# Cross scores of the chunked attention in two matmuls a head, and an earlier split of x in the second layer's attention

## The chip, the cores and the metric

One core of a Trainium2 chip runs the whole program. The metric is the device time of one execution in microseconds. The kernel before was timed in three runs; a run varies by some 0.1% around their median.

## The reference

Four transformer layers, each an attention and a feed-forward part, both with a residual sum and a layer norm after it, over x of 32 batches x 256 tokens x 128 channels in float32. Two of the eight parts are touched.

The **second layer's attention** is an ordinary causal one with 16 heads of 64 channels:

```python
q, k, v = (jnp.einsum('ntc,hdc->nhtd', x_q, w) for w in (w_q, w_k, w_v))
a = where(causal, einsum('nhtd,nhsd->nhts', q, k) / 8, -inf)
y = einsum('nhts,nhsd->nthd', softmax(a), v) @ w_o
```

The **fourth layer's attention** is chunked, with 8 heads of 128 channels and chunks of 64 tokens, so that a batch has four chunks. Within a chunk it is a causal softmax. Across chunks it is linear, with a state that each chunk multiplies by its decay `gamma`:

```python
q, k = rms_norm(q) * qk_gain, rms_norm(k)
y_in = softmax(mask(q_n k_n^T / sqrt(128))) v_n        # inside chunk n
yc = q_n @ state                                       # across chunks
state = state * gamma_n + k_n^T v_n
```

For four chunks the linear part is the same as unmasked scores of chunk n's queries against all keys of chunks 0 to n-1, each block times the product of the decays of the chunks between them. These are the cross scores. There are six blocks of 64 x 64 a head: keys of chunk 0 with queries of chunks 1, 2 and 3, keys of chunk 1 with queries of chunks 2 and 3, and keys of chunk 2 with queries of chunk 3. Blocks of neighbouring chunks need no decay.

## The kernel before

x stays in SBUF (`model_x`, channels on partitions, tokens in the free dimension) through all stages, which run one after the other. Each stage is a program per engine, written out by hand; the engines meet through semaphores (`hold` is a wait for a count). Weights and x are used as pairs of fp32r values, a high part and the rest, so that a projection is three matmul passes; products of two computed values are plain fp32 matmuls, which the profile shows as two instructions each.

**Second layer's attention, `wide_attention` (tiles `l1a_...`).** A step is one pair of heads of one batch; a period is the eight steps of one batch. In step s of period i, TensorE does `project_qk(n+2)` (L257), in step 5 of a period `project_out` of the batch before (L318), `turn` (transposes of probabilities, L279), in steps 4 to 7 one quarter of `project_v` for the next batch (L269), `score(n)` (L288) and `weigh_v(n-4)` (L304). ScalarE copies the projections (`take_qk`, `take_v`), takes the exponentials (`exponent`, L346) and half the transposed probabilities. VectorE's slot is, in this order, `find_top`, `take_o`, in step 5 `add_out`, `copy_second`, `invert`, and in step 3 `split_x(i+1)` (L385), which writes the high part of the next batch's x. GpSimd's slot is `normalise` (L442) and, in step 3, `low_x(i+1)` (L435), which writes the rest and counts up `xs_ready`. Both have two buffers, by the parity of the batch. The first who waits for `xs_ready` in a period is the first `project_v` (L271), in step 4. `SLOTS` (L234) starts at -6, so that the first batch's split, in slot -5, falls inside.

**Fourth layer's attention, `chunked_attention` (tiles `l3a_...`).** A slot is one batch in each of three phases. TensorE does, for batch i-2, `turn_probs` (L1144) for both halves of the tokens; then, mixed, `project_qk` of batch i, `weigh_v` of batch i-2 and `turn_qk` of batch i-1; then `project_v(i, 0)`, the two `score` of batch i-1 (scores inside the chunks), `project_v(i, 1)` and four `cross` of batch i-1 (L1124), one for each pair of heads p. `cross` writes one PSUM bank, 256 columns a head. Its first matmul takes keys 0 to 127 with queries 128 to 255 (L1136), the second keys of chunk 0 with queries of chunk 1 (L1138), the third keys of chunk 2 with queries of chunk 3 (L1140); the last two fill only partitions 0 to 63. Banks are `X_BANK = (1, 2, 0, 1)`, so p = 3 writes the bank of p = 0 again, and must wait:

```python
                elif p < 3:
                    hold(pe, c_ready, 2 * b + p)
                else:
                    hold(pe, xd_ready, PAIRS * b + 1)
                    hold(pe, xc_ready, PAIRS * b + 1)
```

VectorE empties the blocks that need a decay (`take_far`, L1353, counts `xd_ready`), ScalarE the two blocks of neighbouring chunks in partitions 0 to 63 (`take_near`, L1253, after `take_far` of the same pair, counts `xc_ready`). VectorE's order in a slot's last part is two `centre`, two `sum_probs`, two `invert`, `take_far` 0 and 1, two `scale_probs` (L1348), `take_far` 2 and 3. ScalarE's is two `exponent`, `take_v(i, 1)`, `take_root` (L1248, with the load of another function table ahead of it), four `take_near`. `turn_probs` waits for the scaled probabilities and for `take_far` and `take_near` of p = 2 (first half) and p = 3 (second half), since it uses their banks.

Of the kernel before, what the change touches and what calls it, by code (L numbers as in the profile page):

```python
# [12 lines left out]
P = 128  # L13
BATCHES, SEQ = 32, 256
# [94 lines left out]
def layer_norm(nc, layer, c, src, dst, eps=0):  # L109
# [3 lines left out]

    SLOTS, CHUNKS = 4, 8
    with ExitStack() as stack:
        k = Scope(nc, stack, layer)
        centred = [k.bank(f"centred{i}") for i in range(SLOTS)]
        var = [k.bank(f"var{i}") for i in range(SLOTS)]
        sq = k.sb("sq", [P, SLOTS, UNIT])
        rstd = k.sb("rstd", [P, TOKENS])  # L120
# [11 lines left out]
        def _(pe):  # L132
            def step(i, s):
                n, p = SLOTS * i + s, (s - 1) % SLOTS
                if live(n, UNITS):
                    hold(pe, copied, n - SLOTS + 1)
                    nc.tensor.matmul(centred[s][:, :], c.centre[:, :], tokens(src, n),  # L137
# [38 lines left out]
def wide_attention(nc, layer, c, x, w):  # L176
# [3 lines left out]
    PAIRS, STEPS = 8, 8 * BATCHES  # L180
    T_LAG, PV_LAG = 3, 4
# [3 lines left out]
    with ExitStack() as stack:  # L185
# [45 lines left out]
             "xs_high", "xs_ready", "qk_done", "qk_ready", "s_done", "top_ready", "exp_ready", "inv_ready", "probs_ready",  # L231
             "t_done", "pt0_ready", "pt1_ready", "pv_done", "o_ready", "v_done", "v_ready", "y_done", "y_ready"))
        block = stack.enter_context(k.block())
        SLOTS = range(-6, STEPS + PAIRS + PV_LAG)  # L234
        PASSES = ((0, 0), (0, 1), (1, 0))

        V_STEPS, OUT_STEP = (4, 5, 6, 7), 5
# [4 lines left out]
        def live_batch(i):  # L242
            return 0 <= i < BATCHES
# [139 lines left out]
        @block.vector  # L383
        def _(dve):
            def split_x(j):  # L385
                hold(dve, v_done, 4 * (j - 1))
                hold(dve, qk_done, 8 * (j - 1))
                nc.vector.tensor_scalar(xs[j % 2][0][:, :], x[:, j * SEQ:(j + 1) * SEQ], 1.0, None, ALU.mult).then_inc(xs_high, 1)

            def find_top(n):  # L390
                banks = scores[n % 2][:, :].rearrange("p (h t) -> p h t", t=BANK)
                hold(dve, s_done, n + 1)
                hold(dve, exp_ready, 2 * (n - 1))
                nc.vector.tensor_reduce(top[n % 2][:, 0, :], banks[:, :, 0:HALF], AX.X, ALU.max, negate=True)
                nc.vector.tensor_reduce(top[n % 2][:, 1, :], banks[:, :, HALF:3 * HALF], AX.X, ALU.max,  # L395
                                        negate=True).then_inc(top_ready, 1)

            def invert(n):
                hold(dve, exp_ready, 2 * (n + 1))
                hold(dve, probs_ready, n - 1)  # L400
                nc.vector.reciprocal(inv[n % 2][:, :, :], total[n % 2][:, :, :]).then_inc(inv_ready, 1)  # L401

            def copy_second(m):
                hold(dve, t_done, 2 * m + 2)
                hold(dve, pv_done, m - TURNED + 1)
                nc.vector.tensor_copy(probs_t[m % TURNED][:, 1, :], b_t[1][:, 0:3 * HALF]).then_inc(pt1_ready, 1)  # L406

            def take_o(m):
                hold(dve, pv_done, m + 1)
                hold(dve, y_done, m // 8 - 1)  # L410
                nc.vector.tensor_copy(ot[m // 8 % 2][:, m % 8, :], b_o[:, 0:SEQ]).then_inc(o_ready, 1)  # L411

            def add_out(i):
                hold(dve, y_done, i + 1)
                xb = x[:, i * SEQ:(i + 1) * SEQ]
                nc.vector.tensor_tensor(xb, b_o[:, 0:SEQ], xb, ALU.add).then_inc(y_ready, 1)

            for n in SLOTS:
                i, s = n // 8, n % 8
                if live_step(n - 1):  # L420
                    find_top(n - 1)
                if live_step(n - 1 - PV_LAG):
                    take_o(n - 1 - PV_LAG)
                if s == OUT_STEP and live_batch(i - 1):
                    add_out(i - 1)
                if live_step(n - T_LAG):
                    copy_second(n - T_LAG)
                if live_step(n - 1):
                    invert(n - 1)
                if s == 3 and live_batch(i + 1):  # L430
                    split_x(i + 1)

        @block.gpsimd
        def _(pool):
            def low_x(j):  # L435
                hold(pool, xs_high, j + 1)
                hold(pool, v_done, 4 * (j - 1))
                hold(pool, qk_done, 8 * (j - 1))
                nc.gpsimd.tensor_tensor(xs[j % 2][1][:, :], x[:, j * SEQ:(j + 1) * SEQ], xs[j % 2][0][:, :].bitcast(FP32),
                                        ALU.subtract).then_inc(xs_ready, 1)  # L440

            def normalise(n):  # L442
                kept, scale = probs[n % KEPT], inv[n % 2]
                hold(pool, inv_ready, n + 1)
                nc.gpsimd.tensor_tensor(kept[:, :, 0:HALF], kept[:, :, 0:HALF],  # L445
                                        scale[:, 0, :].unsqueeze(2).to_broadcast([P, 2, HALF]), ALU.mult)
                nc.gpsimd.tensor_tensor(kept[:, :, HALF:3 * HALF], kept[:, :, HALF:3 * HALF],  # L447
                                        scale[:, 1, :].unsqueeze(2).to_broadcast([P, 2, SEQ]), ALU.mult).then_inc(probs_ready, 1)

            for n in SLOTS:  # L450
                i, s = n // 8, n % 8
                if live_step(n - 1):
                    normalise(n - 1)
                if s == 3 and live_batch(i + 1):
                    low_x(i + 1)


# [522 lines left out]
def chunked_attention(nc, c, x, w):  # L980
# [3 lines left out]
    H, CHUNK = 8, 64  # L984
    WIDTH = H * P
    PAIRS = H // 2
    RAW = 6
    B = BATCHES
    with ExitStack() as stack:
# [57 lines left out]
        qt, kt = k.sb("qt", [P, H, SEQ]), k.sb("kt", [P, H, SEQ])  # L1047
# [5 lines left out]
        small = [k.bank(f"small{n}") for n in range(3)]  # L1053
        b_f = k.bank("b_f")
        PT_BANK, D_BANK, X_BANK = (0, 1), (2, 0), (1, 2, 0, 1)
# [10 lines left out]
        SLOTS = range(0, B + 2)  # L1066
        PASSES = ((0, 0), (1, 0), (0, 1))

        def live_batch(b):
            return 0 <= b < B  # L1070
# [5 lines left out]
        def _(pe):  # L1076
# [47 lines left out]
            def cross(b, p):  # L1124
                if p == 0:
                    hold(pe, diag_ready, 2 * b)
                    hold(pe, decay_ready, 1)
# [5 lines that stand above are left out]
                bank = small[X_BANK[p]]  # L1133
                for hh in range(2):
                    h, at = 2 * p + hh, hh * SEQ
                    nc.tensor.matmul(bank[:, at:at + P], kt[:, h, 0:P], qt[:, h, P:SEQ], start=hh == 0, stop=True,  # L1136
                                     skip_group_check=True)
                    nc.tensor.matmul(bank[0:CHUNK, at + P:at + 192], kt[:, h, 0:CHUNK], qt[:, h, CHUNK:P], start=False, stop=True,  # L1138
                                     skip_group_check=True)
                    last = nc.tensor.matmul(bank[0:CHUNK, at + 192:at + SEQ], kt[:, h, P:192], qt[:, h, 192:SEQ], start=False,  # L1140
                                            stop=True, skip_group_check=True)
                last.then_inc(x_done, 1)

# [39 lines left out]
            for i in SLOTS:  # L1183
                a, s, y = live_batch(i), live_batch(i - 1), live_batch(i - 2)
# [30 lines left out]
        def _(act):  # L1215
# [37 lines left out]
            def take_near(b, p):  # L1253
                hold(act, xd_ready, PAIRS * b + p + 1)
                hold(act, f_done, b)
                blocks = ptt[0:CHUNK, 2 * p:2 * p + 2, :].rearrange("p h (b t) -> p h b t", t=CHUNK)
                nc.scalar.activation(blocks[:, :, 1:6:4, :],
                                     small[X_BANK[p]][0:CHUNK, :].rearrange("p (h b t) -> p h b t", h=2, t=CHUNK)[:, :, 2:4, :],
                                     ACT.Copy).then_inc(xc_ready, 1)

            for i in SLOTS:
                a, s, y = live_batch(i), live_batch(i - 1), live_batch(i - 2)
# [31 lines left out]
        def _(dve):  # L1294
# [58 lines left out]
            def take_far(b, p):  # L1353
                hold(dve, x_done, PAIRS * b + p + 1)
                hold(dve, f_done, b)
                hold(dve, decay_ready, 1)
                far = small[X_BANK[p]][:, :].rearrange("p (h b t) -> p h b t", h=2, t=CHUNK)[:, :, 0:2, :]
                factor = decay[:, :, b, 2 * p:2 * p + 2].rearrange("p c h -> p h c")
                nc.vector.tensor_tensor(ptt[:, 2 * p:2 * p + 2, P:SEQ].rearrange("p h (b t) -> p h b t", t=CHUNK), far,
                                        factor.unsqueeze(3).to_broadcast([P, 2, 2, CHUNK]), ALU.mult).then_inc(xd_ready, 1)  # L1360

            split_x(0)
            for i in SLOTS:
                a, s, y = live_batch(i), live_batch(i - 1), live_batch(i - 2)
# [895 lines left out]
```

## Time and profile before

| | |
|---|---|
| median of 3 runs | 4670.02 us (4667.4 to 4671.97) |
| profiled execution: its own time | 4656.18 us |
| profiled execution: span from the first to the last instruction | 4654.5 us |
| mean granted TensorE clock | 0.953 |
| TensorE busy (matmuls) | 4143.9 us, 89% |
| TensorE weight loads (beside the matmuls) | 3087.4 us, 66% |
| VectorE, ScalarE, GpSimd busy | 2463.8, 2458.3, 1242.6 us |
| second layer's attention | about 740 to 1926 us |
| fourth layer's attention | about 3484 to 4425 us |

Matmuls are pipelined: each has some 0.2 us of latency beyond the time for which it holds the array, so the durations of single matmuls overlap, and their distance from start to start is what one costs. A view in order of time merges equal neighbours into one row with their count. Engine names are PE (TensorE's matmuls), PEld (its weight loads), DVE (VectorE), ACT (ScalarE), POOL (GpSimd).

### The profile page before, as it was taken

To read this page: it belongs to the slowest core of one execution; us is meant where nothing else is said; L and a number is where in the kernel's file an instruction comes from. 1 tells how busy PE (TensorE), PEld (TensorE's weight loads), DVE (VectorE), ACT (ScalarE), POOL (GpSimd) and SP (SyncE) were. 2 spreads that over 40 slices of the span, in tenths; PEclk is the share of its full clock that TensorE was granted. 3 is DMA by queue.
4 is the path that set the end of the run, shared out by engine and by line. 5 is a ranking of instruction groups with operands and counts; after the bars stand their busy time and mean duration, and the time that the engine had idled before them with its cause. 6 is when DMAs were issued, how large, how long until landed. Compare 5 with 4: busy or idle time off the path is not lost. (4 is left out here: it accounts for less than half of the span.)

```text
span 4654.5 us, 85716 instructions
## 1 busy us (share of the span) xinstructions
PE 4143.9 (89%) x30558; PEld 3087.4 (66%) x30558; DVE 2463.8 (53%) x4069; ACT 2458.3 (53%) x5381; POOL 1242.6 (27%) x1311
## 2 busy tenths in 40 slices
PE   4999876999999999786999986999979999999977
PEld 3666544777777776453777763777758888888844
DVE  4666563444444444434555644444435666666655
ACT  2555545666666666553455544444444555555544
POOL 2322201333333333101333320000004444444400
PEclk9999988999999999897999997999988999999989
DMA  3444300000000000002677750000000000000000
GB/s 110 129 123 124 85 2 28 1 1 1 2 1 1 2 1 2 10 0 57 168 181 179 180 132 25 1 0 0 1 21 1 2 1 1 2 1 2 1 5 36
DMA packets 200317, 188.70 MB, mean 41 GB/s; under 512 B 37529, under 2 KB 196840, under 8 KB 199162
## 3 DMA queue, kind: packets, MB, share of 16 engines
q1 hardware_dynamic: 196864, 182.53, 15.2%
q8 instruction: 243, 3.98, 0.4%
q10 hardware_dynamic: 3072, 1.05, 0.1%
q14 instruction: 138, 1.13, 0.1%
HBM read 104.71 MB, written 63.96 MB: 36 GB/s over the span
## 5 line engine op out<-in xcount | busy, mean ns | idle before, releaser
L352 ACT ACTIVATE l1a_probs<-l1a_scores,l1a_top 128x128 f32<-128x128 f32 (+1 forms) x1024 | 423.4, 428 | 5.9 <-DVE l1a_top L395 5.9
L1775 ACT ACTIVATE l2a_pt<-l2a_s_t 128x512 f32<-128x512 f32 x384 | 229.4, 603 | 275.4 <-PE l2a_s_t L1648 275.3
L890 PE MATMUL l2f_b_h<-l2f_act,l2f_wh 128*128 128x512 f32 x1536 | 364.4, 398 | 6.6 <-DVE l2f_act L975 5.3
L445 POOL TENSOR_TENSOR l1a_probs<-l1a_probs,l1a_inv 128x256 f32<-128x256 f32 x256 | 156.8, 613 | 726.0 <-DVE l1a_inv L401 726.0
L890 PEld LDWEIGHTS l2f_b_h<-l2f_act,l2f_wh 128*128 128x128 f32 x1536 | 290.3, 189 | 78.2 <-DVE l2f_act L975 5.7
L1775 ACT ACTIVATE l0a_pt<-l0a_s_t 128x512 f32<-128x512 f32 x384 | 229.7, 600 | 205.5 <-PE l0a_s_t L1648 203.9
L344 ACT ACTIVATE l1a_qk<-l1a_b_p 128x512 f32<-128x512 f32 x256 | 152.9, 597 | 332.3 <-PE l1a_b_p L265 332.3
L1422 POOL TENSOR_TENSOR l3a_raw<-l3a_raw,l3a_rms 128x1024 f32<-128x1024 f32 x64 | 184.7, 2904 | 432.9 <-DVE l3a_rms L1305 432.9
L447 POOL TENSOR_TENSOR l1a_probs<-l1a_probs,l1a_inv 128x512 f32<-128x512 f32 x256 | 266.2, 1040 | 0.0
L1932 POOL TENSOR_SCALAR_AFFINE_SELECT l2a_pt<-l2a_pt 128x512 f32<-128x512 f32 x256 | 162.4, 635 | 375.4 <-ACT l2a_pt L1775 375.4
L1417 POOL TENSOR_TENSOR l3a_sq<-l3a_raw 128x1024 f32<-128x1024 f32 x128 | 239.5, 1891 | 5.9 <-ACT l3a_raw L1230 5.9
L298 PE MATMUL l1a_scores<-l1a_qk 64*128 64x128 f32 (+1 forms) x2048 | 237.8, 351 | 0.0
L313 PE MATMUL l1a_b_o<-l1a_probs_t,l1a_vb 128*64 128x256 f32 (+1 forms) x2048 | 222.9, 338 | 2.6 <-DVE l1a_ot L411 2.6
L352 ACT ACTIVATION_READ_ACCUMULATOR l1a_probs<-l1a_scores,l1a_top 128x1 f32 x1024 | 220.5, 215 | 0.0
L401 DVE RECIPROCAL l1a_inv<-l1a_total 128x4 f32<-128x4 f32 x256 | 45.6, 178 | 330.3 <-ACT l1a_probs L352 330.3
L961 DVE TENSOR_TENSOR l2f_act<-l2f_gelu,l2f_act 128x512 fp32r<-128x512 f32 x128 | 88.7, 693 | 246.7 <-ACT l2f_act L926 246.5
L284 PE MATMUL l1a_b_t<-const_ident,l1a_probs 128*128 128x128 f32 x1536 | 209.8, 272 | 0.6 <-ACT l1a_probs_t L361 0.3
L313 PEld LDWEIGHTS l1a_b_o<-l1a_probs_t,l1a_vb 128*64 128x64 f32 x2048 | 124.4, 136 | 123.8 <-issue 85.9
L1323 DVE TENSOR_REDUCE l3a_ss<-l3a_sq 128x8 f32<-128x1024 f32 x128 | 154.5, 1215 | 95.7 <-POOL l3a_sq L1417 95.7
L1230 ACT ACTIVATE l3a_raw<-l3a_ring 128x1024 f32<-128x1024 f32 x128 | 131.3, 1026 | 129.5 <-PE l3a_ring L1080 129.5
L1842 DVE TENSOR_REDUCE l2a_tops<-l2a_s_near 128x4 f32<-128x512 f32 x128 | 88.6, 692 | 209.6 <-PE l2a_s_near L1661 209.5
L406 DVE COPY l1a_probs_t<-l1a_b_t 128x384 f32<-128x384 f32 x256 | 142.4, 556 | 106.3 <-PE l1a_b_t L284 102.2
(330 smaller groups left out, 10542.9 us busy)
## 6 DMA issues: line engine op xcount, KB each, us to landing
l2a_dqk<-l2a_qk SPq DMA_DIRECT2D x64, 512.0 KB, 4.1
l2a_qz<-l2a_dqk SPq DMA_DIRECT2D x192, 128.0 KB, 3.5
l2a_kz<-l2a_dqk SPq DMA_DIRECT2D x96, 256.0 KB, 4.4
l0a_qz<-l0a_dq SPq DMA_DIRECT2D x128, 96.0 KB
l0a_kz<-l0a_dk SPq DMA_DIRECT2D x32, 384.0 KB
l0a_dq<-l0a_qk SPq DMA_DIRECT2D x32, 256.0 KB, 2.4
l0a_dk<-l0a_qk SPq DMA_DIRECT2D x32, 256.0 KB, 2.7
l2a_o_c<-l2a_o_raw SPq DMA_DIRECT2D x128, 64.0 KB, 2.5
```

What stands on the lines that cost most here:

```text
L284: last = nc.tensor.transpose(b_t[hh][:, b * P:(b + 1) * P], probs[m % KEPT][:, hh, b * P:(b + 1) * P], c.ident[:, :])
L298: last = nc.tensor.matmul(banks[hh][:, qb * HALF:HALF + qb * SEQ], qk[n % QK][rows, 0, qb * HALF:(qb + 1) * HALF], qk[n % QK][rows, 1, 0:( ...
L313: last = nc.tensor.matmul(b_o[hh * D:(hh + 1) * D, kb * HALF:SEQ], vb[i % 2][:, kb, 2 * p + hh, :], probs_t[m % TURNED][:, hh, kb * SEQ:kb ...
L352: last = nc.scalar.activation(probs[n % KEPT][:, hh, cols], scores[n % 2][:, hh * BANK + cols.start:hh * BANK + cols.stop], ACT.Exp, bias= ...
L445: nc.gpsimd.tensor_tensor(kept[:, :, 0:HALF], kept[:, :, 0:HALF], scale[:, 0, :].unsqueeze(2).to_broadcast([P, 2, HALF]), ALU.mult)
L447: nc.gpsimd.tensor_tensor(kept[:, :, HALF:3 * HALF], kept[:, :, HALF:3 * HALF], scale[:, 1, :].unsqueeze(2).to_broadcast([P, 2, SEQ]), ALU ...
L890: last = nc.tensor.matmul(b_h[m % 2][:, :], wh[layer_n][wi][:, (m * M + kt) * P:(m * M + kt + 1) * P], act_out[layer_n][xi][:, kt, :], sta ...
L1323: nc.vector.tensor_reduce(ss[b % 2][:, n, :], sq[u % 2][:, :, :], AX.X, ALU.add).then_inc(ss_ready, 1)
L1417: nc.gpsimd.tensor_tensor(sq[u % 2][:, :, :], rows, rows, ALU.mult).then_inc(sq_ready, 1)
L1422: nc.gpsimd.tensor_tensor(rows, rows, rms[b % 2][:, n, :].unsqueeze(2).to_broadcast([P, H, P]), ALU.mult).then_inc(np_ready, 1)
L1775: nc.scalar.activation(pt[m % PT][:, u, :, :], s_t[n % 2][:, :].rearrange("p (h t) -> p h t", h=4), ACT.Exp, scale=a.scale).then_inc(exp_r ...
L1932: nc.gpsimd.affine_select(out=pt[m % PT][:, u, :, :], in_=pt[m % PT][:, u, :, :], pattern=[[0, 4], [1, P]], base=0, channel_multiplier=-1, ...
```

## The change

In `cross`, the second and third matmul of a head go and the first grows. The block of chunk 1's queries now stands first in the bank, so its columns are in the order of the queries 64 to 255, and a second matmul takes keys of chunks 2 and 3 with queries of chunk 3. Both have 128 keys, thus all 128 partitions of the output; the surplus blocks (partitions 64 to 127 of columns 0 to 63 and 192 to 255) are written and read by nobody. The reads of `take_near` and `take_far` follow the new order of the blocks.

```diff
-                    nc.tensor.matmul(bank[:, at:at + P], kt[:, h, 0:P], qt[:, h, P:SEQ], start=hh == 0, stop=True,
+                    nc.tensor.matmul(bank[:, at:at + 192], kt[:, h, 0:P], qt[:, h, CHUNK:SEQ], start=hh == 0, stop=True,
                                      skip_group_check=True)
-                    nc.tensor.matmul(bank[0:CHUNK, at + P:at + 192], kt[:, h, 0:CHUNK], qt[:, h, CHUNK:P], start=False, stop=True,
-                                     skip_group_check=True)
-                    last = nc.tensor.matmul(bank[0:CHUNK, at + 192:at + SEQ], kt[:, h, P:192], qt[:, h, 192:SEQ], start=False,
+                    last = nc.tensor.matmul(bank[:, at + 192:at + SEQ], kt[:, h, P:SEQ], qt[:, h, 192:SEQ], start=False,
                                             stop=True, skip_group_check=True)
...
-                                     small[X_BANK[p]][0:CHUNK, :].rearrange("p (h b t) -> p h b t", h=2, t=CHUNK)[:, :, 2:4, :],
+                                     small[X_BANK[p]][0:CHUNK, :].rearrange("p (h b t) -> p h b t", h=2, t=CHUNK)[:, :, 0:4:3, :],
...
-                far = small[X_BANK[p]][:, :].rearrange("p (h b t) -> p h b t", h=2, t=CHUNK)[:, :, 0:2, :]
+                far = small[X_BANK[p]][:, :].rearrange("p (h b t) -> p h b t", h=2, t=CHUNK)[:, :, 1:3, :]
```

In `wide_attention`, `split_x(i + 1)` on VectorE and `low_x(i + 1)` on GpSimd move from step 3 to step 1 of the period, and the slots start one earlier, so that the first batch's split keeps a slot.

```diff
-        SLOTS = range(-6, STEPS + PAIRS + PV_LAG)
+        SLOTS = range(-7, STEPS + PAIRS + PV_LAG)
...
-                if s == 3 and live_batch(i + 1):
+                if s == 1 and live_batch(i + 1):
                     split_x(i + 1)
...
-                if s == 3 and live_batch(i + 1):
+                if s == 1 and live_batch(i + 1):
                     low_x(i + 1)
```

## Rows read from the trace of the kernel before

**Rows 1.** Windows: us, busy us (x) of PE, PEld, DVE, ACT, POOL, PEclk, DMA.

```profile
740.00:1926.00 1186.00, 1122.55 (x8593) 816.53 (x8594) 546.04 (x1354) 738.46 (x2696) 434.22 (x544) 0.99 0.01 2
1926.00:2000.00 74.00, 52.47 (x120) 23.18 (x118) 32.24 (x45) 45.90 (x66) 0.00 (x0) 0.84 0.05 14
3530.00:4425.00 895.00, 892.10 (x8769) 753.14 (x8769) 597.15 (x815) 496.00 (x656) 422.19 (x211) 1.00 0.01 2
```

**Rows 2.** Waits of the whole span: total us, times, longest.

```profile
PE l1a_b_p L275 <- POOL l1a_xs L439: 67.7, 32, 30.2
```

**Rows 3.** Timeline of PE, steps 4 to 6 of one period: start us, us.

```profile
1205.66 0.62 PE L265 MATMUL l1a_b_p<-l1a_xs,l1a_wq 128*128 128x256 f32 x3
...
1208.46 0.96 PE L275 MATMUL l1a_b_p<-l1a_wv,l1a_xs 128*128 128x512 f32 x3 [1.17 <-POOL l1a_xs L439]
...
1211.24 0.62 PE L265 MATMUL l1a_b_p<-l1a_xs,l1a_wq 128*128 128x256 f32 x3
...
1212.06 3.63 PE L321 MATMUL l1a_b_o<-l1a_ot,l1a_wo 128*128 128x256 f32 x16
...
1218.87 0.61 PE L265 MATMUL l1a_b_p<-l1a_xs,l1a_wq 128*128 128x256 f32 x3
...
1223.33 0.39 PE L265 MATMUL l1a_b_p<-l1a_xs,l1a_wq 128*128 128x256 f32 x1
```

**Rows 4.** Timelines of DVE, POOL and ACT in the same period's steps 3 and 4.

```profile
1205.95 0.28 DVE L388 TENSOR_SCALAR l1a_xs<-model_x 128x256 fp32r<-128x256 f32 x1
1207.68 0.72 POOL L439 TENSOR_TENSOR l1a_xs<-model_x,l1a_xs 128x256 fp32r<-128x256 f32 x1
1209.46 0.60 ACT L367 ACTIVATE l1a_vb<-l1a_b_p 128x512 f32<-128x512 f32 x1 [0.16 <-PE l1a_b_p L275]
1209.33 0.18 DVE L401 RECIPROCAL l1a_inv<-l1a_total 128x4 f32<-128x4 f32 x1 [1.37 <-ACT l1a_probs L352]
1210.56 0.42 DVE L394 TENSOR_REDUCE l1a_top<-l1a_scores 128x2 f32<-128x256 f32 x1 [1.05 <-PE l1a_scores L298]
1211.50 0.41 DVE L411 COPY l1a_ot<-l1a_b_o 128x256 f32<-128x256 f32 x1
```

**Rows 5.** Timeline of PE in one batch's cross scores, and the first work behind them.

```profile
4021.27 0.38 PE L1136 MATMUL l3a_small<-l3a_qt,l3a_kt 128*128 128x128 f32 x2
...
4023.54 0.49 PE L1136 MATMUL l3a_small<-l3a_qt,l3a_kt 128*128 128x128 f32 x2
4023.96 0.33 PE L1138 MATMUL l3a_small<-l3a_qt,l3a_kt 128*64 128x64 f32 x2
4024.12 0.28 PE L1140 MATMUL l3a_small<-l3a_qt,l3a_kt 128*64 128x64 f32 x2
4024.34 0.49 PE L1136 MATMUL l3a_small<-l3a_qt,l3a_kt 128*128 128x128 f32 x2
...
4027.30 0.28 PE L1140 MATMUL l3a_small<-l3a_qt,l3a_kt 128*64 128x64 f32 x2
4027.51 2.23 PE L1151 MATMUL l3a_small<-const_ident,l3a_probs 64*64 64x64 f32 x64
```

**Rows 6.** Timeline of PE: fp32 matmuls of one 128*128 shape, earlier in that slot.

```profile
4004.02 1.47 PE L1163 MATMUL l3a_b_f<-l3a_ptt,l3a_vt 128*128 128x256 f32 x8
4005.32 1.91 PE L1103 MATMUL l3a_ring<-const_ident,l3a_raw 128*128 128x128 f32 x16
4007.07 1.25 PE L1163 MATMUL l3a_b_f<-l3a_ptt,l3a_vt 128*128 128x256 f32 x6
```

**Rows 7.** Timelines of ACT and DVE beside the cross scores.

```profile
4024.42 0.86 ACT L1257 ACTIVATE l3a_ptt<-l3a_small 64x256 f32<-64x256 f32 x2
...
4028.07 0.38 ACT L1257 ACTIVATE l3a_ptt<-l3a_small 64x256 f32<-64x256 f32 x1 [1.21 <-DVE l3a_ptt L1359]
4024.44 0.42 DVE L1359 TENSOR_TENSOR l3a_ptt<-l3a_small,l3a_decay 128x256 f32<-128x256 f32 x1 [1.16 <-PE l3a_small L1140]
4024.78 1.28 DVE L1350 TENSOR_TENSOR l3a_probs<-l3a_probs,l3a_inv 128x512 f32<-128x512 f32 x2
```

## The prediction

> **What bounds the kernel now.** I read the windows of the two stages first. TensorE works 1122.6 of 1186 us in the second layer's attention and 892.1 of 895 us in the fourth's, both at a granted clock of 0.99 to 1.00, while VectorE, ScalarE and GpSimd have a third to two thirds of their time free [rows 1]. So both edits are judged on TensorE: what leaves its queue, and what it waits for once that has left.
>
> The waits name one stall of TensorE in the second layer's attention: L275, the value projection, waits for L439, the rest of x, 32 times and 67.7 us, 30.2 of them once, at the stage's start [rows 2]. That leaves 37.5 us for 31 periods, 1.21 each. The order of time shows where: in step 4 TensorE idles 1.17 us [rows 3], since the split starts on VectorE at 1205.95, GpSimd takes its part only behind a normalisation, from 1207.68 to 1208.40, and the projection starts at 1208.46 [rows 3, 4].
>
> In the fourth layer's attention nothing is waited for; the reader is to look at distances. From the first cross matmul (4021.27) to the first `turn_probs` (4027.51) are 6.24 us for eight heads, and a head repeats in 0.80 (23.54 to 24.34) [rows 5]. Its columns explain only half of that. Where the shape stays 128*128, two heads of L1163 (each 256 and 128 columns, every matmul as two instructions, 1536 columns in all) take 4004.02 to 4005.32, 0.85 ns a column, and sixteen 128-column instructions take 4005.32 to 4007.07, 0.109 us each [rows 6]. A head of `cross` has 2 x 256 columns, so 0.43 us. The rest stands at the changes of shape: L1138 begins 0.42 after L1136, where two such instructions cost 0.22, so 0.20 is lost going to 128*64, and after L1140's second instruction (0.06 behind its first, at 24.12) the next head begins 0.16 later, a tenth lost on the way back [rows 5].
>
> **Part one, the earlier split.** Step 4 lasts 1205.66 to 1211.24, 5.58 us; step 6, with the same work for TensorE, 1218.87 to 1223.33, 4.46 [rows 3]. Without the stall step 4 saves 1.12. What is late next? ScalarE is free at 1209.30 (9.46 less 0.16 idle) for the copy of 0.60 that the next step's projections wait for, so 1209.90 against their new start, 1210.12: it fits. VectorE's reciprocal ends at 1209.51, fixed by the exponentials; `find_top` would like to start 1.12 earlier, at 1209.44, and starts 0.07 late; `take_o` follows, and `project_out` (1212.06) starts 0.15 behind its end (1211.91), so these 0.07 reach TensorE [rows 3, 4]. 1.05 us remain, 31 times: **32.6 us**.
>
> The moved instructions are 0.28 on VectorE and 0.72 on GpSimd a period [rows 4]. Two steps earlier they meet the same neighbours as now: steps 0 to 3 have neither value projection nor output, and what they delay there (`find_top`, the next normalisation) they delay in step 3 today. No DMA moves, no queue is passed but the two engines' own. The buffer written was last read before the period's start (its last projection is two steps ahead of its scores), so its wait is met. The extra slot is empty on every engine. I cost all this at nothing; the cover is the free time of both engines [rows 1]. If it were gone, 0.28 a period on VectorE's path would be 9 us.
>
> **Part two, two matmuls.** A head has now four instructions of 128*128: two of 192 columns, two of 64. 192 columns at 0.85 ns are 0.163. For 64 columns under a full weight load the trace has no row: bounds are their columns, 0.054, and the full price of a 128-column instruction behind its load, 0.109 [rows 6]. I take 0.109, since L1103's price is for the same load and a load cannot be shorter for having less to hide behind. A head is 0.544 in place of 0.80. If no one waits, eight heads from 4021.27 put the last instruction at 25.51, and one change of shape (0.15 behind it, from L1140's second instruction, 27.36, to 27.51) the `turn_probs` at 25.66: 1.85 earlier [rows 5].
>
> But someone waits. p = 3 writes the bank of p = 0 and needs `take_near(0)`, which ScalarE starts at 4024.42 with no idle before it, straight behind the value copy, a table load and the root, none of which hang on the cross scores; two of them take 0.86, so the first ends at 24.85 [rows 7]. TensorE would be at p = 3 at 21.27 + 6 x 0.544 = 24.53. With 0.15 for the hand-over (as above, load included) it starts at 25.00, and `turn_probs` at 25.00 + 2 x 0.544 + 0.04 = 26.13: **1.38 earlier** instead of 1.85.
>
> Do the others keep up? Pair 1 is done by 23.6 (21.27 + 4 x 0.544 and some latency), `take_far(1)` (0.42) by 24.05, the two scalings (1.28) by 25.35, `take_far(2)` by 25.75, `take_near(2)` (0.38) by 26.15: the first `turn_probs` just makes it. p = 3 is complete by 26.2, `take_far(3)` and `take_near(3)` by 27.1; now 28.07 + 0.38 stands 0.94 behind the first `turn_probs`, then again about 0.95, so the second keeps its distance [rows 5, 7]. Everything later in the slot hangs on these and moves along. Thirty-one slots at 1.38 and the last, in which no value copy or root delays ScalarE, at 1.85: **44.6 us**.
>
> **Sum.** 32.6 + 44.6 = 77.2. The profiled execution took 4656.2 us, giving 4579. The three runs' median is 13.8 higher than that execution; nothing in the trace ties the difference to these stages, so I keep it: 4670.0 - 77.2 = **4593**.
>
> **Rivals.**
> (a) *TensorE is not held at p = 3*, because the real price of 64 columns or the hand-over differ or ScalarE comes earlier: at most 1.85 x 32 = 59, with part one 92, giving 4578. Against it: ScalarE's start is bound by its own work. With 64 columns at 0.054 the wait would only grow and the total hold.
> (b) *The lost time stays between a head's two matmuls*, being due to the change of operands and not of shape. L1138 to L1140 change operands in one shape and lose nothing (0.16 to L1140 for 2 x 64 columns) [rows 5], against it. A head would be 0.16 x 2 + 0.11 x 2 + 0.30 = 0.84 or more, 0.04 slower, 11 us in 256 heads; with part one 4649.
> (c) *Part one's stall is replaced*, by ScalarE's copy or VectorE in step 4, whose margins are 0.2 and none [rows 4]: half of it kept gives 4609, nothing 4625.
> (d) *Weight loads aren't hidden.* Each 128-column load (0.109) would stand in full before its instruction. Then a head is 4 x 0.109 + 0.43 = 0.87, 0.07 worse than now, 18 us in all; with part one 4655. L1163's eight instructions would take 0.87 more than the 1.30 they do [rows 6], so I give it next to nothing.
> The Trainium skill, "TensorE: Matmul & The Clock Gate", in Part 3 (packing small matmuls), says that a weight load overlaps running matmuls only if it goes to another group of rows, which here would be never. By that rule the time is that of (d); this trace disagrees, with 1.30 us for eight full-row instructions and their loads.
> (e) *Slower: the clock.* TensorE gets its first idle time in the fourth layer's attention, about 0.4 us a slot before p = 3. Where it idles long the clock falls: 0.84 between 1926 and 2000, at a stage's change, a mean of the full 2.4 GHz and the lower 1.2 [rows 1]. A microsecond of work at 1.2 GHz costs one more. To end over 0.2% slower, 77 + 9 us must be lost, so 86 us of that stage's work, a tenth, must run at 1.2 GHz. Against it: the second layer's attention has a stall of 1.17 us in each period at 0.99 [rows 1, 3].
> That the change doesn't do what it says can be excluded from the diff: six blocks are written and the same six read.
>
> **How the numbers follow.** A measurement of this kernel tells 0.2%, 9 us, from no change. Chances: the forecast 0.76, (a) 0.09, (b) 0.03, (c) 0.08, (d) 0.01, (e) 0.03. The range takes in (a), with 59 for part two and 35 for part one (4576), a few us for stages that start at another phase of the clock, and half of (c): 4573 to 4613. Faster by over 0.2% are all but (e): 0.95 with something taken off for what I overlook; same 0.03; slower 0.02.
>
> **What would show it.** Step 4 of a period 4.5 us and no wait of L275 for L439 but the first; the split's rows in step 1; other steps unchanged at their length. In the fourth layer's attention a slot 1.4 us shorter; 192- and 64-column instructions 0.16 and 0.11 apart with no jump between heads; a wait of L1136 for L1257 of 0.3 to 0.5 us in every slot but the last; clock still 1.00. Wrong would be a jump between the two matmuls of a head, a wait of `turn_probs`, a new wait in steps 4 or 5, or a lower clock in either stage.

## The result and the profile after

The changed kernel took 4576.78 us (median of 4 runs, 4574.03 to 4581.03), the kernel before 4668.71 in the same comparison. The ratio is 0.9819, 95% interval 0.9801 to 0.9837, which stands for 84 us, while the two medians are 91.9 us apart. The forecast was 4593 within 4573 to 4613. The profiled execution took 4577.32 us, against 4656.18 of the one the forecast worked from: 78.9 us less, where the sum said 77.2. Why the medians are further apart is taken up below, under the number.

The page of the changed kernel, its span and its first part:

```profile
span 4575.6 us, 84692 instructions
...
PE 4080.6 (89%) x30046; PEld 3072.6 (67%) x30046; DVE 2459.2 (54%) x4069; ACT 2451.1 (54%) x5381; POOL 1242.9 (27%) x1311
```

1024 instructions fewer are the 256 matmuls that went, each two instructions and their two loads. The windows of the two steady stages (columns as in rows 1):

```profile
740.00:1892.00 1152.00, 1126.34 (x8605) 818.31 (x8606) 545.88 (x1356) 738.91 (x2702) 434.26 (x544) 0.99 0.01 1
3530.00:4348.00 818.00, 806.08 (x7917) 714.05 (x7916) 570.76 (x782) 474.53 (x633) 408.51 (x204) 1.00 0.01 2
```

The granted clock is what it was [rows 1]. In the fourth layer's attention TensorE now has idle time, 12 of 818 us.

**The second layer's attention.** Over the whole span, the value projection's waits for the rest of x, against 67.7 us in 32 times [rows 2]:

```profile
PE l1a_b_p L275 <- POOL l1a_xs L439: 30.3, 1, 30.3
```

Only the stage's start is left. One period in order of time, first TensorE's step 4 with the start of step 5, then GpSimd two steps earlier:

```profile
1188.09 0.62 PE L265 MATMUL l1a_b_p<-l1a_xs,l1a_wq 128*128 128x256 f32 x3
...
1189.80 0.94 PE L275 MATMUL l1a_b_p<-l1a_wv,l1a_xs 128*128 128x512 f32 x3
...
1192.56 0.62 PE L265 MATMUL l1a_b_p<-l1a_xs,l1a_wq 128*128 128x256 f32 x3
```

```profile
1182.23 1.04 POOL L447 TENSOR_TENSOR l1a_probs<-l1a_probs,l1a_inv 128x512 f32<-128x512 f32 x1
1183.23 0.73 POOL L439 TENSOR_TENSOR l1a_xs<-model_x,l1a_xs 128x256 fp32r<-128x256 f32 x1
1185.13 0.61 POOL L445 TENSOR_TENSOR l1a_probs<-l1a_probs,l1a_inv 128x256 f32<-128x256 f32 x1 [1.18 <-DVE l1a_inv L401]
```

Step 4 lasts 4.47 us and L275 has no wait. `low_x` ends at 1183.96, 5.8 us before it, where in [rows 4] it ended 0.06 before; it lies in a gap of GpSimd, which still idles 1.18 us behind it. Taking the starts of the first L265 of each step over all periods, step 4 went from 5.58 to 4.47 us, in the first period from 7.38 to 5.93; from the second period on all other steps kept their length within 0.02. That is 30 x 1.11 + 1.45 = 34.8 us.

**The fourth layer's attention.** TensorE in the cross scores of one batch; against it stand [rows 5]:

```profile
3936.33 0.49 PE L1136 MATMUL l3a_small<-l3a_qt,l3a_kt 128*128 128x192 f32 x2
3936.65 0.33 PE L1138 MATMUL l3a_small<-l3a_qt,l3a_kt 128*128 128x64 f32 x2
3936.82 0.54 PE L1136 MATMUL l3a_small<-l3a_qt,l3a_kt 128*128 128x192 f32 x2
3937.20 0.33 PE L1138 MATMUL l3a_small<-l3a_qt,l3a_kt 128*128 128x64 f32 x2
3937.37 0.54 PE L1136 MATMUL l3a_small<-l3a_qt,l3a_kt 128*128 128x192 f32 x2
...
3939.39 0.33 PE L1138 MATMUL l3a_small<-l3a_qt,l3a_kt 128*128 128x64 f32 x2
3939.99 0.56 PE L1136 MATMUL l3a_small<-l3a_qt,l3a_kt 128*128 128x192 f32 x2 [0.26 <-ACT l3a_ptt L1255]
...
3941.20 2.23 PE L1149 MATMUL l3a_small<-const_ident,l3a_probs 64*64 64x64 f32 x64
3943.36 1.66 PE L1080 MATMUL l3a_ring<-l3a_wq,l3a_xs 128*128 128x512 f32 x6
```

A head repeats in 0.55 us, without a jump: 3936.82 to 3937.37. The step from one pair to p = 3 is 39.39 to 39.99, 0.60, where it is 0.17 between other heads: TensorE is 0.43 late there, the wait for `take_near(0)` (the row shows 0.26 of it as idle) and the load that it no longer hides. From the first cross matmul to `turn_probs` are 4.87 us, against 6.24. Slots, from first cross matmul to first cross matmul, went from 28.57 to 27.19, 1.38 each, and the 31 distances from 878.8 to 836.0, so 42.8 us. In the last slot the cross scores became 1.1 shorter, but `turn_probs` then waits, and starts 5.90 behind the first cross matmul in place of 6.34:

```profile
4343.24 2.08 PE L1149 MATMUL l3a_small<-const_ident,l3a_probs 64*64 64x64 f32 x64 [0.58 <-DVE l3a_ptt L1357]
```

So this half gave 42.8 + 0.4 = 43.2 us, and both together 78.0. That this comes so close to the 78.9 between the two profiled executions is in part luck: in the stages that were not changed the second execution was 3.9 us ahead before the second layer's attention, lost 4.7 between the two attentions and gained 1.4 after the fourth's.

ScalarE and VectorE beside it, against [rows 7]:

```profile
3939.48 0.63 ACT L1255 ACTIVATE l3a_ptt<-l3a_small 64x256 f32<-64x256 f32 x2
3940.66 0.38 ACT L1255 ACTIVATE l3a_ptt<-l3a_small 64x256 f32<-64x256 f32 x1 [0.55 <-DVE l3a_ptt L1357]
```

`take_near(2)` ends at 3941.04, 0.16 ahead of `turn_probs`. Two waits thus stand close together. At p = 3 the hand-over took 0.13 (39.48 + 0.38 to 39.99), so that even without that wait `turn_probs` could start hardly earlier, for `take_near(2)`.

### The profile page after: what moved, and what is told of

The parts are those of the page before. It is cut to its first block and busy times, and to the rows that moved or that the text cites. A ratio compares the mean times of both kernels' runs of the same rounds, so it can differ in the third digit from the quotient of the medians.

```text
span 4575.6 us, 84692 instructions
## 1 busy us (share of the span) xinstructions
PE 4080.6 (89%) x30046; PEld 3072.6 (67%) x30046; DVE 2459.2 (54%) x4069; ACT 2451.1 (54%) x5381; POOL 1242.9 (27%) x1311
## 3 DMA queue, kind: packets, MB, share of 16 engines
q10 hardware_dynamic: 3072, 1.05, 0.1%
```

## Experiments

**Both kernels once more.** Neither has an edit.

> The kernel before once more, for its own scatter. Theory 1 (the 13.8 us between the profiled execution and the median of the kernel before belong to single executions, through TensorE's clock outside the two stages): its profiled execution and its timed ones scatter over some 4655 to 4672, ratio 1.000, and the time in excess of 4655 stands as more us at the lower clock, none of it in the steady periods of the two stages. Rival (the timed executions are longer by a constant): the profiled one is again near 4656 and all timed ones near 4670.

> The changed kernel once more beside the kernel before. Theory 1: 4574 to 4582, ratio 0.981 to 0.983. If the carried 13.8 us had been right for it too, 4590 or more in its timed executions.

The kernel before gave 4657.91 us as the median of 12 runs, 4646.56 to 4672.16, ratio to its twin 0.9995 (0.998 to 1.001). The changed kernel gave 4583.33, 4570.81 to 4591.67, ratio 0.9832 (0.981 to 0.9853), so 78 us of 4660.59. The median lies a little above the 4574 to 4582 that was expected, the ratio just past 0.981 to 0.983. Single executions of one kernel scatter over 26 us, and a profiled one may lie anywhere in it; the 0.1% given for a run's variation ahead of the prediction was too small. The traces show a large part of that scatter in the program's first stage: the first matmul of the second stage, in three executions whose programs are the same up to there (the kernel before twice, then the run with the cross scores alone).

```profile
L137 PE MATMUL ln_centred<-model_x,const_centre x256: 592/592/1192, 576.0 to 4627.5; 128*128 x96, 128*128 128x512 f32 x32
```

```profile
L137 PE MATMUL ln_centred<-model_x,const_centre x256: 592/592/1193, 570.7 to 4631.4; 128*128 x96, 128*128 128x512 f32 x32
```

```profile
L137 PE MATMUL ln_centred<-model_x,const_centre x256: 592/592/1193, 590.8 to 4602.7; 128*128 x96, 128*128 128x512 f32 x32
```

576.0, 570.7 and 590.8 us (the numbers in front of "to"), with 22, 9 and 42 us of that first stage at 1.2 GHz. Step 4 and slot are the same in both profiled executions of the kernel before to 0.01 us. So the first theory holds in that the 13.8 us were scatter: the timed executions lie on both sides of 4656. Its second part, that the excess stands as more time at the lower clock, is not shown: the second execution of the kernel before has the shorter first stage, a mean granted clock of 0.954 against 0.953, and still took 3.9 us longer. What starts the lower clock in the first stage was not tried.

**The split alone.**

```diff
-        SLOTS = range(-6, STEPS + PAIRS + PV_LAG)
+        SLOTS = range(-7, STEPS + PAIRS + PV_LAG)
...
-                if s == 3 and live_batch(i + 1):
+                if s == 1 and live_batch(i + 1):
                     split_x(i + 1)
...
-                if s == 3 and live_batch(i + 1):
+                if s == 1 and live_batch(i + 1):
                     low_x(i + 1)
```

> Only the earlier split. Theory: step 4 of a period goes from 5.58 to 4.47 us, 31 times, and the first period's from 7.38 to some 5.9, so 35 us less than before (ratio 0.9925); the fourth layer's attention keeps its slot of 28.57. Rival: part of the gain of the whole change came from both together or from the clock, then this one gives under 30 or over 40.

4624.64 us, ratio 0.9924 (0.9905 to 0.9942). Step 4 is 4.47, the slot 28.57. As the theory said.

**The cross scores alone.**

```diff
-                    nc.tensor.matmul(bank[:, at:at + P], kt[:, h, 0:P], qt[:, h, P:SEQ], start=hh == 0, stop=True,
+                    nc.tensor.matmul(bank[:, at:at + 192], kt[:, h, 0:P], qt[:, h, CHUNK:SEQ], start=hh == 0, stop=True,
...
```

The rest of the change's lines in `cross`, `take_near` and `take_far` are in it too, those of `wide_attention` are not.

> Only the two matmuls a head. Theory: a slot goes from 28.57 to 27.18 us, 32 slots, so 44 us less than before (ratio 0.9905), and step 4 of the other attention stays at 5.58. Rival as for the other half: under 39 or over 50.

4617.71 us, ratio 0.9914 (0.9894 to 0.9933). The slot is 27.17, step 4 5.58. The two halves add up within their intervals: 0.76% and 0.86% against 1.68% together.

**Is it the shape or the number of matmuls?** Two kernels take it apart. The first gives the changed kernel three matmuls again, all of the full shape:

```diff
-                    nc.tensor.matmul(bank[:, at:at + 192], kt[:, h, 0:P], qt[:, h, CHUNK:SEQ], start=hh == 0, stop=True,
+                    nc.tensor.matmul(bank[:, at + CHUNK:at + 192], kt[:, h, 0:P], qt[:, h, P:SEQ], start=hh == 0, stop=True,
+                                     skip_group_check=True)
+                    nc.tensor.matmul(bank[:, at:at + CHUNK], kt[:, h, 0:P], qt[:, h, CHUNK:P], start=False, stop=True,
                                      skip_group_check=True)
```

> The changed kernel with three matmuls a head again, all of the full 128*128 shape (queries of chunks 2 and 3, of chunk 1, and the second matmul as changed). Theory (the lost time of the kernel before stood at the changes of shape): no jumps, six instructions 0.11 apart, a head 0.65, no wait before p = 3, a slot of 27.6 us, the stage some 13 us longer than in the changed kernel. Rival (the number of matmuls, or the change of operands, costs): a slot near 28.5, as before the change.

```profile
3961.34 0.44 PE L1136 MATMUL l3a_small<-l3a_qt,l3a_kt 128*128 128x128 f32 x2
3961.61 0.33 PE L1138 MATMUL l3a_small<-l3a_qt,l3a_kt 128*128 128x64 f32 x2
3961.78 0.39 PE L1140 MATMUL l3a_small<-l3a_qt,l3a_kt 128*128 128x64 f32 x2
3962.01 0.44 PE L1136 MATMUL l3a_small<-l3a_qt,l3a_kt 128*128 128x128 f32 x2
```

A head is 0.67 us (3961.34 to 3962.01), no wait before p = 3, and the slot 27.73. It has as many matmuls as the kernel before and the same columns, and keeps 0.84 of the 1.38 a slot. It is 0.13 above what was expected, eight heads of 0.67 in place of 0.654. One execution took 4610.09.

The second keeps two matmuls and makes the second narrow again:

```diff
-                    last = nc.tensor.matmul(bank[:, at + 192:at + SEQ], kt[:, h, P:SEQ], qt[:, h, 192:SEQ], start=False,
+                    last = nc.tensor.matmul(bank[0:CHUNK, at + 192:at + SEQ], kt[:, h, P:192], qt[:, h, 192:SEQ], start=False,
```

> The changed kernel with the second matmul as narrow as it was (keys of chunk 2 alone, 128*64); two matmuls a head. Theory (shape): both jumps remain, a head 0.78, a slot of 28.5 us, so nearly all of the gain of this half is gone though the third matmul is too. Rival (number of matmuls): a third fewer instructions give at least half of the 1.39 a slot, so 27.9 or less.

```profile
3966.36 0.49 PE L1136 MATMUL l3a_small<-l3a_qt,l3a_kt 128*128 128x192 f32 x2
3966.77 0.33 PE L1138 MATMUL l3a_small<-l3a_qt,l3a_kt 128*64 128x64 f32 x2
3967.03 0.59 PE L1136 MATMUL l3a_small<-l3a_qt,l3a_kt 128*128 128x192 f32 x2
3967.55 0.33 PE L1138 MATMUL l3a_small<-l3a_qt,l3a_kt 128*64 128x64 f32 x2
3967.81 0.59 PE L1136 MATMUL l3a_small<-l3a_qt,l3a_kt 128*128 128x192 f32 x2
```

The same columns and as many instructions as the changed kernel, but the tile is 64 wide in every second matmul. The first head is shorter in every kernel; from the second on, L1138 stands 0.52 behind L1136 instead of 0.38, the next L1136 0.26 behind L1138 instead of 0.17, and a head repeats in 0.78 (3967.03 to 3967.81). The slot is 28.47, one execution 4627.02. So a third fewer matmuls with both changes of shape gain 0.10 a slot.

The four kernels give a head as 0.80 (three matmuls, shape changes), 0.78 (two, shape changes), 0.67 (three, one shape) and 0.55 (two, one shape). While the shape changes, one matmul fewer is worth 0.02. One shape is worth 0.13 with three matmuls, and only then one matmul fewer is worth another 0.12. The loss of the kernel before thus stood at the changes of shape, as the forecast said; but the gain of 0.25 needs both, since three full matmuls still pay for six full loads (6 x 0.11 = 0.66 against 0.43 of columns), which 64 columns cover only in part.

The loads show what a change does: first this kernel, where the first load of each shape starts together with its matmul, then the changed one, where they start 0.16 and 0.06 ahead of the matmuls at 3937.20 and 3937.37.

```profile
3967.03 0.30 PEld L1136 LDWEIGHTS l3a_small<-l3a_qt,l3a_kt 128*128 128x128 f32 x2
3967.55 0.19 PEld L1138 LDWEIGHTS l3a_small<-l3a_qt,l3a_kt 128*64 128x64 f32 x2 [0.23 <-issue]
```

```profile
3937.04 0.35 PEld L1138 LDWEIGHTS l3a_small<-l3a_qt,l3a_kt 128*128 128x128 f32 x2
3937.31 0.30 PEld L1136 LDWEIGHTS l3a_small<-l3a_qt,l3a_kt 128*128 128x128 f32 x2
```

A head of 0.78 less the 0.43 of its columns leaves 0.35. By an estimate, 0.11 of that is the full load that is no longer hidden and 0.05 the half one, which leaves some 0.1 us for each of the two changes. The Trainium skill, "TensorEngine Tiling (Array Packing)", under Key Properties, says that changing the tiling mode, not just the tile, drains TensorE; these rows agree.

**Which queue made the split late?** The changed kernel with only GpSimd's part back in step 3:

```diff
-                if s == 1 and live_batch(i + 1):
+                if s == 3 and live_batch(i + 1):
                     low_x(i + 1)
```

> The changed kernel with GpSimd's low_x back in step 3, VectorE's split_x still in step 1. Theory (the projection was late because low_x stands behind a normalisation in GpSimd's step 3): the stall of 1.17 us a period is back in full, step 4 is 5.58 and the stage 35 us longer than in the changed kernel. Rival (VectorE's split was the late one): low_x starts earlier and step 4 is at most 5.0.

In the stretch from 800 to 1850 us, 29 periods:

```profile
PE l1a_b_p L275 <- POOL l1a_xs L439: 33.9, 29, 1.3
```

1.17 a period, step 4 5.58, one execution 4628.59. VectorE's part alone gains nothing: the wait is for GpSimd's part, which in step 3 stands behind a normalisation.

**The wait before p = 3.** Four kernels look for what the changed one leaves. The first moves one copy on ScalarE:

```diff
                     take_v(i, 1)
+                if s:
+                    take_near(i - 1, 0)
+                if a:
                     take_root(i)
                 if s:
-                    for p in range(PAIRS):
+                    for p in range(1, PAIRS):
                         take_near(i - 1, p)
```

> The changed kernel with take_near(0) ahead of take_root on ScalarE, so that p = 3 finds its bank free. Theory (take_near(2) is the next in line): the wait of L1136 goes, but take_near(2), behind table load, root and take_near(1), still ends about 0.1 before the old start of turn_probs, so a slot is 27.1 in place of 27.18. Rival (the wait before p = 3 is all that holds the slot): a slot of 26.75, 14 us in the stage.

```profile
3937.10 0.55 PE L1136 MATMUL l3a_small<-l3a_qt,l3a_kt 128*128 128x192 f32 x2
...
3938.18 2.08 PE L1149 MATMUL l3a_small<-const_ident,l3a_probs 64*64 64x64 f32 x64 [0.36 <-ACT l3a_ptt L1255]
3940.19 1.67 PE L1080 MATMUL l3a_ring<-l3a_wq,l3a_xs 128*128 128x512 f32 x6
```

```profile
3937.26 0.77 ACT L1255 ACTIVATE l3a_ptt<-l3a_small 64x256 f32<-64x256 f32 x2
3938.31 0.38 ACT L1255 ACTIVATE l3a_ptt<-l3a_small 64x256 f32<-64x256 f32 x1 [0.28 <-DVE l3a_ptt L1360]
```

```profile
3937.20 0.42 DVE L1360 TENSOR_TENSOR l3a_ptt<-l3a_small,l3a_decay 128x256 f32<-128x256 f32 x1
```

No wait at p = 3; in its place `turn_probs` waits 0.36 for ScalarE. The slot is 27.03, 0.16 gained of the 0.43; one execution took 4571.52. Yet `turn_probs` starts 4.85 behind the first cross matmul, hardly earlier than the 4.87 of the changed kernel. The gain is in `turn_probs` itself: started behind a wait, it takes 2.01 us to the next row (3938.18 to 3940.19), where it takes 2.16 in the changed kernel (3941.20 to 3943.36). Why is not shown.

ScalarE's first row is `take_near` 1 and 2, straight behind table load and root; the second is `take_near(3)`, for which the first `turn_probs` does not wait. `take_near(2)` ends at 3938.03, 0.15 ahead of `turn_probs`. It starts 0.39 behind `take_near(1)` (0.77 less 0.38), where two such copies in a row stand 0.25 apart in the changed kernel (0.63 less 0.38), for VectorE's `take_far(2)` ends only at 3937.62. So both engines are in line: without its 0.14 on VectorE, `take_near(2)` would still stand behind ScalarE's own queue. With VectorE's order changed as well,

```diff
                     scale_probs(i - 1, 0)
-                    scale_probs(i - 1, 1)
                     take_far(i - 1, 2)
+                    scale_probs(i - 1, 1)
                     take_far(i - 1, 3)
```

> take_near(0) ahead of take_root as in the run before, and take_far(2) ahead of the second scaling on VectorE. Theory (after the table load and the root, ScalarE itself is late for take_near(2), not VectorE): the slot stays at 27.0, within 0.06 of 27.03. Rival (take_near(2) was late for take_far(2), behind two scalings): a slot of 26.75.

the slot is 26.89 (one execution 4570.00): neither theory's number, but between them. VectorE's order was worth 0.14, all of it in the start of `turn_probs` (4.72 behind the first cross matmul), and the rest stayed with ScalarE and with the scalings, as the waits of `turn_probs` tell (3540 to 4280 us, 27 slots; total us, times, longest):

```profile
PEld l3a_small L1149 <- DVE l3a_probs L1351: 8.9, 27, 0.3
...
PE l3a_small L1149 <- ACT l3a_ptt L1255: 6.0, 27, 0.2
```

The last pair moves the root, with its table load, to where ScalarE waits anyway, with VectorE's new order and without it:

```diff
                     take_v(i, 0)
...
+                if a:
+                    take_root(i)
                 if s:
                     exponent(i - 1, 0)
                     exponent(i - 1, 1)
                 if a:
                     take_v(i, 1)
-                    take_root(i)
```

> The changed kernel with take_root between take_v(i, 0) and the exponentials, where ScalarE waits anyway, and take_far(2) ahead of the second scaling. Theory: no wait of TensorE at p = 3 nor at turn_probs, the full 1.85 a slot of the forecast: a slot of 26.7 in place of 27.18, 14 us off the changed kernel (ratio to the kernel before 0.979 to 0.981). Rival (the two table loads delay the exponentials by over 1 us and all behind them): a slot of 27.2 or more.

> The same without VectorE's reordering. Theory: take_far(2) is now late behind two scalings, take_near(2) ends 0.5 later than with it, and the slot is 27.2, so no gain without both. Rival (only ScalarE's order counts): a slot of 26.7.

With both, ScalarE and TensorE read:

```profile
3930.22 1.28 ACT L1248 ACT_TABLE_LOAD   x1
3931.52 0.32 ACT L1248 ACTIVATE l3a_ss<-l3a_ss,const_eps 128x32 f32<-128x32 f32 x1
3931.86 1.28 ACT L1244 ACT_TABLE_LOAD   x1
3933.15 1.15 ACT L1244 ACTIVATE l3a_probs<-l3a_probs 128x512 f32<-128x512 f32 x2
3934.21 1.00 ACT L1240 ACTIVATE l3a_vt<-l3a_ring 128x1024 f32<-128x1024 f32 x1
3935.69 0.77 ACT L1255 ACTIVATE l3a_ptt<-l3a_small 64x256 f32<-64x256 f32 x2 [0.48 <-DVE l3a_ptt L1358]
```

```profile
3937.07 0.55 PE L1136 MATMUL l3a_small<-l3a_qt,l3a_kt 128*128 128x192 f32 x2
3937.45 0.33 PE L1138 MATMUL l3a_small<-l3a_qt,l3a_kt 128*128 128x64 f32 x2
3937.71 2.24 PE L1149 MATMUL l3a_small<-const_ident,l3a_probs 64*64 64x64 f32 x64
```

TensorE waits nowhere, and the slot is 26.75: 1.82 below the kernel before, near the 1.85 that the forecast had for the case without waits. The kernel took 4568.19 us (median of 5, 4560.95 to 4578.28), ratio 0.9799 (0.9773 to 0.9825). Against the changed kernel's 0.9832 that is the 14 us expected, but the intervals overlap; by the runs' times alone it isn't settled, by the slots (0.44 x 32 = 14 us) it is. Without VectorE's order the slot is 27.03, and TensorE waits up to 0.4 us at `turn_probs` for `take_near(2)`. Expected were 27.2 and no gain, so this order alone does give 0.16. Its one execution took 4596.95, more than the changed kernel's median, with a first stage of 588 us against 574; the difference has the size of the scatter above and is not in the slots. For 26.75 both orders are needed; VectorE's order alone, on the changed kernel, was not tried.

## Why the prediction was right, and where it was off

*The bound.* TensorE's queue set the time of both stages; what left it came back as time, less the new stall. Shown by the two halves alone, 0.9924 and 0.9914, which add up.

*Part one.* Step 4 at the length of step 6: 4.47 for the 4.46 read off. The 0.07 that I took off for VectorE's late `find_top` did not come: steps 4 and 5 together shortened by 1.11 and not 1.05. I had taken the reciprocal's time as fixed: in the changed kernel it starts 3.63 behind the step's start where it was 3.67 (1191.72 and 1209.33), and `find_top` starts 0.02 before it ends. So 34.8 in place of 32.6, 0.4 of it from the first period, which shortened by 1.45. That the wait was GpSimd's is shown by the run that put only its part back.

*Part two.* 0.55 a head for 0.544, no jump at the changes of operands, the stall at p = 3 for ScalarE's `take_near(0)`, and 1.38 a slot as forecast. That the lost half of a head's time stood at the changes of shape is shown by the two kernels with three full and two narrow matmuls; they also show that half of the gain came only with the matmul that went. The price of 64 columns behind a full load, the one unknown, is 0.17 for L1138's two instructions plus 0.05 that the second adds to the next L1136: the sum of a head comes out right. In the last slot I expected no wait, since ScalarE is free there, and 1.85 us. TensorE waited 0.54 at p = 3 all the same:

```profile
4341.38 0.56 PE L1136 MATMUL l3a_small<-l3a_qt,l3a_kt 128*128 128x192 f32 x2 [0.54 <-ACT l3a_ptt L1255]
```

Without a projection ahead of it, `cross` starts closer behind the scores, and VectorE's sums and reciprocals are late instead. With the 0.58 at `turn_probs`, a wait that the forecast had named as a sign of being wrong, the slot gave 0.4 us and not 1.85, once: 43.2 for this half in place of 44.6.

*Rivals.* (a), no wait at p = 3, was wrong as a forecast but near as a price: against its 1.85 a slot, the kernel with the early root and VectorE's new order reached 1.82. (b) and (d) fell by the trace after: no jump, and loads hidden but for 0.12 a head. With (d) falls the rule of the Trainium skill quoted there, that loads overlap only matmuls on other rows: all heads use all 128 rows, and their four loads, 0.11 each, and 0.43 us of columns fit into 0.55. (c), another wait in step 4, fell. (e) fell, the clock stayed at 0.99 and 1.00.

*The number.* 4593 against 4577, though the sum, 77.2, was right to 2 us. Part of that is luck too: part one came 2.2 higher and part two 1.4 lower. The step that missed is the last: I kept the 13.8 us between the profiled execution and the median of three. They were scatter: the kernel before has a median of 4658 to 4661 in its longer series, not 4670, and the changed kernel's profiled execution already lay at the median of its own four. So the 91.9 us between the two medians of the result overstate the gain; the 78 us of the longer series fit the steps and slots. By the profiled execution alone the forecast had been 4579, and the changed kernel's longer series has a median of 4583.

## What to carry to other kernels

Look at the distance from start to start of small matmuls, not at their durations or TensorE's busy share: a busy share of over 99% hid that nearly a third of a head's time in the cross scores (0.80 to 0.55 us) could go. Changes between tiles 128 and 64 wide were the loss, and while they lasted a matmul fewer gained next to nothing. Writing surplus blocks to keep one shape was cheaper than a narrow tile: the moving columns are the same. When TensorE is made faster, list which bank is written again first and what else stands in the queue of the engine that empties it; here a table load and a root in front of a copy, and two scalings on a second engine in front of another, took back a quarter of the possible gain.

## Not expected of the hardware

Twelve executions of one kernel on one core scattered over 26 us of 4660, and nine later ones of it over 33 us (4649.79 to 4682.67). The first stage alone differed by 20 us between three executions, with 9 to 42 us at the lower clock in it. A 64-column instruction behind the full load of the same shape follows its partner in 0.06 to 0.11 us, depending on what ran before: in the run with three full matmuls the six instructions of a head do not all stand 0.11 apart, and a head is 0.67 and not 0.654.
